# A per-sample mixed 1x1 convolution with residual: x loaded in runs of 16 KB and multiplied on 32-row tiles

## The chip, the cores and the metric

One core of a Trainium2 chip runs the whole program. The metric is the device time of one execution in microseconds (us), the median of several runs. The profile is one execution, recorded by the hardware; its span covers the instructions of the core.

## The reference

For each of 128 samples a small network turns a row of `cond` into eight attention weights; these mix eight 64x64 matrices and eight bias vectors, and the sample's own matrix is applied to its 64 channels of 1024 values. The input is added.

```python
h = gelu(cond @ W0 + b0)
h = gelu(h @ W1 + b1)
att = softmax(h @ W2 + b2)                        # (128, 8)
agg_w = einsum('bk,koi->boi', att, weight)        # (128, 64, 64)
agg_b = att @ bias_k                              # (128, 64)
out = x + einsum('boi,bih->boh', agg_w, x) + agg_b[:, :, None]
```

x and the output are (128, 64, 1024) in float32, 33.55 MB each.

## The kernel before

**Layout.** The 128 samples are taken eight at a time (EIGHTS = 16 such groups, n), and each eight as two quads (j). A partition is one sample of the quad and one pair of channels: `(t q)`, t of 4 samples, q of 32 pairs. It holds for each j the two channels (r) of its pair, 2 x 1024 values, which lie together in memory: 8 KB a run. `ring` has 10 slots of 2 MB (16 KB a partition). The output leaves from the same slot in the same layout.

**Queues.** SP issues the loads (lines 138 to 149). Load n waits, from n = 10 on, until the store of slot n - 10 has landed. Load 0 is split in two, and `w1` and `w2` go between. ACT issues the other small loads (lines 195 to 201) and the 16 stores (line 224), each after the second quad of its slot has been written by DVE and ACT; at its end it waits for the last ten stores.

**Prologue.** PE, ACT and DVE compute the attention. DVE multiplies it with a mask (line 254, `att_blocks`); PE mixes the weights of all samples with 16 matmuls on 32-row tiles (line 329), in two halves that fill the eight PSUM banks; DVE transposes them into `blocks` (lines 270 and 273) and adds 1 on the diagonal for the residual (line 279, first for the eight quads up to `SOON`, then for the rest). DVE also writes `bias_mixed` (line 264).

**A step** is one quad (32 steps, g). POOL masks its weight blocks so that each pair of samples in 64 partitions has a block-diagonal matrix (`stage_blocks`, line 175, two multiplies) and copies x from the ring into `staged_x` (`stage_x`, line 169). Both go to one of PAIR = 2 buffers, so POOL waits for `multiplied` of two steps earlier. PE (lines 334 to 349, a hardware loop over pairs of steps) waits for both and for the PSUM banks (`straight_free`, `crossed_free`), then issues 8 matmuls: 2 half rows of 512 columns, 2 channels ri that accumulate, 2 halves i of the partitions, each a tile of 64 rows x 128 columns. The output rows of a sample come out in the order that lets DVE write half of them to the partitions they are on ("straight", line 286) and ACT the other half across the halves ("crossed", line 219). Each adds its bias on the way from PSUM to the ring. Every queue works in the order of its program; only semaphores tie them.

Of the kernel before, what the change touches and what calls it, by code (L numbers as in the profile page):

```python
# [5 lines left out]
def cond_resid_kernel(nc, x, cond, w0, b0, w1, b1, w2, b2, weight, bias_k, out):  # L6
# [15 lines left out]
    EIGHTS = QUADS // 2  # L22
# [7 lines left out]
    assert TG * TO * C == 2 * BANK and 2 * TR == NB and PAIR * 2 * HB == NB  # L30
# [3 lines left out]

    x_eights = x.rearrange("(n j t) (q r) h -> n (t q) j (r h)", j=2, t=T, r=2)
# [3 lines left out]
    with ctx:  # L39
# [15 lines left out]
        att_blocks = sb("att_blocks", [P, TG, T, QUADS])  # L55
# [11 lines left out]
        eyes = sb("eyes", [P, Q])  # L67
# [27 lines left out]
        first_quad_in = sem("first_quad_in")  # L95
# [19 lines left out]
        def mixed_weights(z, ri):  # L115

            return psum.rearrange("p (z t o q i) -> p z i t o q", z=2, t=TR, o=2 * TO, i=2)[:, z, ri, :, :, :]

        def block_places(z, ri):

            return blocks.rearrange("p n i r (t z q) -> p z i t q r n", t=TR, z=2)[:, z, ri, :, :, :, :]
# [4 lines left out]
        def out_row(g, i, r):  # L126

            k = g % PAIR * 2 + i
            return psum[half(r), k * H:(k + 1) * H]

        def slot(n):
            return ring[:, n % SLOTS, :, :, :].rearrange("p j r h -> p j (r h)")

        def place(g, i, r):

            return ring[half(i), g // 2 % SLOTS, g % 2, r, :]
# [14 lines left out]
        def gpsimd_program(pool):  # L151
# [228 lines left out]
```

## Time and profile before

| | us |
|---|---|
| median of 3 runs | 164.69 (164.62 to 164.77) |
| the profiled execution | 164.92 |
| its span | 163.4 |
| PE busy | 122.7 |
| POOL busy | 99.1 |
| DVE busy | 95.7 |
| ACT busy | 74.5 |

HBM reads are 33.89 MB and writes 33.55 MB, 413 GB/s over the span. The profile divides the span into 40 slices and gives for each the mean busy share of the 16 DMA engines and what they moved; it also has the packets of each queue, the waits of each engine by who ended them, and the instructions grouped by line. A matmul of float32 is recorded as two records, each with its own weight load (PEld). L345 means line 345 of the kernel.

### The profile page before, as it was taken

The numbers are of one execution on the slowest core, as the hardware profiler recorded it, in microseconds if no ns is written. First come the engines' busy times: TensorE is split into PE (matmuls) and PEld (weight loads), VectorE is DVE, ScalarE is ACT, GpSimd is POOL, SyncE is SP. The second block draws the span as 40 slices with busy tenths as digits, with TensorE's granted clock in tenths as the row PEclk, the third lists the DMA queues.
The fourth block names the chain that finished last, engine by engine and source line by source line (L and its number), as shares of the span: only waits on it lengthen the run. The fifth ranks groups of instructions, "written<-read, shape, count | busy, mean of one in ns | idle before, by whom it ended". The sixth has DMA issues, their size and how long they took to land.

```text
span 163.4 us, 1633 instructions
## 1 busy us (share of the span) xinstructions
PE 122.7 (75%) x562; PEld 60.9 (37%) x562; DVE 95.7 (59%) x88; ACT 74.5 (46%) x70; POOL 99.1 (61%) x104
## 2 busy tenths in 40 slices
PE   0469304999999999999999999999999999200000
PEld 0246202444444454444545444444545454000000
DVE  2016992077776677776777766777767777600000
ACT  0350000066765666655676655767556666500000
POOL 1016208088888788888888887888888883000000
PEclk9999955699999999999999999999999999955555
DMA  5999999999999999999999999999999999999995
GB/s 167 398 392 423 423 425 421 417 423 421 425 431 427 425 429 427 425 423 427 431 425 429 427 423 429 431 423 429 431 421 429 433 421 429 431 423 429 431 425 213
DMA packets 9465, 67.47 MB, mean 413 GB/s; under 512 B 756, under 2 KB 1270, under 8 KB 1270
## 3 DMA queue, kind: packets, MB, share of 16 engines
q1 hardware_dynamic: 4656, 33.63, 49.8%
q10 hardware_dynamic: 4806, 33.82, 49.1%
q14 instruction: 3, 0.02, 0.0%
HBM read 33.89 MB, written 33.55 MB: 413 GB/s over the span
## 4 chain that ended last, share of the span: by engine, by line
PE 73%; DVE 7%; DMA 3%; POOL 2%; ACT 1%; issue 1%; DVEq 0%; POOLq 0%
PE psum L345 69%; DMA cond_sb<-in_cond_dram 3%; DVE blocks L270 2%; DVE blocks L273 2%; DVE ring L286 2%; POOL staged_blocks L175 2%; PE psum L329 1%; ACT L209 1%; PE psum L315 1%; PE psum L303 0%; PE psum L299 0%; PE psum L297 0%; PE psum L301 0%; DVE blocks L279 0%; PE psum L310 0%
## 5 line engine op out<-in xcount | busy, mean ns | idle before, releaser
L345 PE MATMUL psum<-staged_x,staged_blocks 64*128 64x512 f32 x512 | 113.0, 601 | 9.1 <-POOL staged_blocks L175 9.1
L286 DVE TENSOR_SCALAR ring<-psum,bias_mixed 64x1024 f32<-64x1024 f32 x64 | 82.1, 1283 | 34.9 <-PE psum L345 34.4
L219 ACT ACTIVATE ring<-psum,bias_mixed 64x1024 f32<-64x1024 f32 x64 | 71.0, 1110 | 59.6 <-PE psum L345 59.2
L345 PEld LDWEIGHTS psum<-staged_x,staged_blocks 64*128 64x128 f32 x512 | 54.2, 190 | 67.7 <-issue 67.7
L169 POOL COPY staged_x<-ring 128x2048 f32<-128x2048 f32 x32 | 60.4, 1889 | 2.1 <-DVE att_blocks L254 2.1
L175 POOL TENSOR_SCALAR staged_blocks<-blocks,sample_mask 128x128 f32<-128x128 f32 x64 | 39.1, 623 | 24.6 <-PE psum L345 17.8
L158 POOL COPY bias_wide<-bias_sets 8x128 f32<-8x128 f32 x2 | 0.5, 281 | 9.6 <-DMA bias_sets<-in_L_cond_bias_k_dram 9.6
L293 PE MATMUL psum<-identity,cond_sb 128*128 128x128 f32 x1 | 0.5, 477 | 6.3 <-DMA cond_sb<-in_cond_dram 6.3
L329 PE MATMUL psum<-wsets,att_blocks 32*128 32x256 f32 x32 | 4.1, 631 | 0.0
L270 DVE STREAM_TRANSPOSE blocks<-psum 128x1024 f32<-128x1024 f32 x2 | 3.7, 1910 | 0.2 <-PE psum L329 0.2
L273 DVE STREAM_TRANSPOSE blocks<-psum 128x1024 f32<-128x1024 f32 x2 | 3.6, 1865 | 0.0
L204 ACT ACT_TABLE_LOAD x1 | 1.3, 1283 | 4.2 <-issue 4.2
L329 PEld LDWEIGHTS psum<-wsets,att_blocks 32*128 32x128 f32 x32 | 2.7, 321 | 0.8 <-DVE bias_mixed L264 0.7
L240 DVE COPY cond_t<-psum 128x128 f32<-128x128 f32 x1 | 0.3, 292 | 4.6 <-PE psum L293 4.6
L293 PEld LDWEIGHTS psum<-identity,cond_sb 128*128 128x128 f32 x1 | 0.2, 183 | 6.3 <-DMA cond_sb<-in_cond_dram 6.3
L279 DVE TENSOR_TENSOR blocks<-blocks,eyes 128x512 f32<-128x512 f32 (+1 forms) x2 | 2.4, 1222 | 0.1
L243 DVE TENSOR_REDUCE neg_max<-psum 128x1 f32<-128x8 f32 x1 | 0.2, 168 | 3.6 <-PE psum L307 3.6
L264 DVE COPY bias_mixed<-psum 32x32 f32<-32x32 f32 x8 | 1.5, 187 | 0.8 <-PE psum L315 0.7
L310 PE MATMUL psum<-identity,att 128*128 128x128 f32 x1 | 0.5, 474 | 1.5 <-DVE att L248 1.5
L204 ACT ACTIVATE h_t<-psum 128x128 f32<-128x128 f32 x1 | 0.3, 278 | 2.8 <-PE psum L299 2.8
L315 PE MATMUL psum<-att_t,bias_wide 8*128 8x128 f32 x4 | 1.2, 456 | 0.4 <-DVE att_t L252 0.4
L209 ACT ACT_TABLE_LOAD x1 | 1.3, 1283 | 0.0
(31 smaller groups left out, 12.6 us busy)
## 6 DMA issues: line engine op xcount, KB each, us to landing
out_dram<-ring ACTq DMA_DIRECT2D x16, 2048.0 KB, 26.4
ring<-in_x_dram SPq DMA_DIRECT2D x15, 2048.0 KB, 23.2
ring<-in_x_dram SPq DMA_DIRECT2D x2, 1024.0 KB, 6.3
wsets<-in_L_cond_weight_dram ACTq DMA_DIRECT2D x1, 128.0 KB, 8.5
cond_sb<-in_cond_dram ACTq DMA_DIRECT2D x1, 64.0 KB, 5.5
w_sb<-in_L_cond_W_dram SPq DMA_DIRECT2D x1, 64.0 KB
w_sb<-in_L_cond_W_dram ACTq DMA_DIRECT2D x1, 64.0 KB
b_sb<-in_L_cond_b_dram ACTq DMA_DIRECT2D x2, 0.5 KB
```

Source lines behind the costliest of these rows:

```text
L169: nc.gpsimd.tensor_copy(staged_x[:, g % PAIR, :, :], ring[:, g // 2 % SLOTS, g % 2, :, :]).then_inc(x_staged, 1)
L175: last = nc.gpsimd.tensor_scalar(staged_blocks[:, g % PAIR, :, :, u, :].rearrange("p a e q -> p (a e) q"), blocks[:, g, :, :, :].rearrange ...
L204: nc.scalar.activation(h1_t[:], h1_ps, ACT.Gelu).then_inc(h1_ready, 1)
L209: nc.scalar.activation(exps[:], logits_ps, ACT.Exp, bias=neg_max[:], accum_out=exp_sum[:]).then_inc(exps_ready, 1)
L219: last = nc.scalar.activation(place(g, i, 1 - i), out_row(g, i, 1 - i), ACT.Identity, bias=bias_mixed[half(1 - i), 1, g:g + 1])
L270: nc.vector.transpose(block_places(0, ri), mixed_weights(0, ri)).then_inc(transposed, 1)
L273: nc.vector.transpose(block_places(1, ri), mixed_weights(1, ri)).then_inc(transposed, 1)
L279: nc.vector.tensor_tensor(out=same, in0=same, in1=eyes[:].unsqueeze(1).unsqueeze(1) .to_broadcast([P, few.stop - few.start, 2, Q]), op=ALU ...
L286: last = nc.vector.tensor_scalar(place(g, i, i), out_row(g, i, i), bias_mixed[half(i), 0, g:g + 1], None, ALU.add)
L315: last = nc.tensor.matmul(bias_ps[:, r, :], bias_wide[:, r, :, :].rearrange("k t q -> k (t q)"), att_t[:], start=True, stop=True)
L329: last = nc.tensor.matmul(psum[:, k * TO * C:(k + 1) * TO * C], att_blocks[rows, g, :, :].rearrange("p w n -> p (w n)"), wsets[rows, :], s ...
L345: last = nc.tensor.matmul(psum[:, k * H + b * BANK:k * H + (b + 1) * BANK], staged_blocks[half(i), p, ri, :, :, :].rearrange("p e u q -> p ...
```

## The change

A partition now stands for one of eight samples and four neighbouring channels: `(w s)`, w of 8 samples, s of 16 fours. Its slot is one run of 16 KB (four channels r of 1024). Stores keep the old layout in memory: two runs of 8 KB, for which the weight blocks are arranged so that outputs land on the right partitions. A step is no longer a quad with whole rows but all eight samples with half a row (512 columns): 16 matmuls on tiles of 32 rows x 128 columns, four channels accumulating. Both steps of a slot use the same weight blocks, so the odd step copies the staged ones instead of masking again. DVE's eviction becomes a tensor_tensor with the bias broadcast from SBUF, over two banks at a time; ACT's is four instructions of 512 where there were two of 1024. The mask product is written in four parts, and the transposes are eight of 512 elements. POOL waits for both halves of slot 0 before its first copy. The weights and masks are permuted to fit.

```diff
-    x_eights = x.rearrange("(n j t) (q r) h -> n (t q) j (r h)", j=2, t=T, r=2)
+    x_eights = x.rearrange("(n w) (s r) h -> n (w s) r h", w=W, r=4)
     out_eights = out.rearrange("(n j t) (q r) h -> n (t q) j (r h)", j=2, t=T, r=2)
...
-        ring = sb("ring", [P, SLOTS, 2, 2, H])
-
-        blocks = sb("blocks", [P, QUADS, 2, 2, Q])
-
-
-        staged_x = sb("staged_x", [P, PAIR, 2, H])
-        staged_blocks = sb("staged_blocks", [P, PAIR, 2, 2, 2, Q])
+        ring = sb("ring", [P, SLOTS, 4, H])
+
+        blocks = sb("blocks", [P, 4, 2, Q, EIGHTS])
+
+
+        staged_x = sb("staged_x", [P, PAIR, 4, BANK])
+        staged_blocks = sb("staged_blocks", [P, PAIR, 4, 2, 2, Q])
...
-                    sp.dma_start(slot(0)[:, 0, :], x_eights[0, :, 0, :]).then_inc(first_quad_in, 16)
+                    sp.dma_start(slot(0)[:, 0:2, :], x_eights[0, :, 0:2, :]).then_inc(first_rows_in, 16)
...
-                    sp.dma_start(slot(0)[:, 1, :], x_eights[0, :, 1, :]).then_inc(x_in[0], 16)
+                    sp.dma_start(slot(0)[:, 2:4, :], x_eights[0, :, 2:4, :]).then_inc(x_in[0], 16)
...
             def stage_x(g):
+                n = g // HB
                 if g == 0:
-                    pool.wait_ge(first_quad_in, 16)
-                else:
-                    pool.wait_ge(x_in[g // 2 % SLOTS], 16 * (g // 2 // SLOTS + 1))
+                    pool.wait_ge(first_rows_in, 16)
+                pool.wait_ge(x_in[n % SLOTS], 16 * (n // SLOTS + 1))
                 if g >= PAIR:
                     pool.wait_ge(multiplied, g - PAIR + 1)
-                nc.gpsimd.tensor_copy(staged_x[:, g % PAIR, :, :], ring[:, g // 2 % SLOTS, g % 2, :, :]).then_inc(x_staged, 1)
+                nc.gpsimd.tensor_copy(staged_x[:, g % PAIR, :, :], slot(n)[:, :, columns(g)]).then_inc(x_staged, 1)
 
             def stage_blocks(g):
                 if g >= PAIR:
                     pool.wait_ge(multiplied, g - PAIR + 1)
-                for u in range(2):
-                    last = nc.gpsimd.tensor_scalar(staged_blocks[:, g % PAIR, :, :, u, :].rearrange("p a e q -> p (a e) q"),
-                                                   blocks[:, g, :, :, :].rearrange("p a e q -> p (a e) q"),
-                                                   sample_mask[:, u:u + 1], None, ALU.mult)
+                if g > 0:
+
+                    pool.wait_ge(blocks_staged, g)
+                if g % HB == 0:
+                    for u in range(2):
+                        last = nc.gpsimd.tensor_scalar(staged_blocks[:, 0, :, :, u, :].rearrange("p a e q -> p (a e) q"),
+                                                       blocks[:, :, :, :, g // HB].rearrange("p a e q -> p (a e) q"),
+                                                       sample_mask[:, u:u + 1], None, ALU.mult)
+                else:
+                    last = nc.gpsimd.tensor_copy(staged_blocks[:, 1, :, :, :, :].rearrange("p a e u q -> p (a e u q)"),
+                                                 staged_blocks[:, 0, :, :, :, :].rearrange("p a e u q -> p (a e u q)"))
                 last.then_inc(blocks_staged, 1)
 
 
-            pool.wait_ge(att_blocked, 1)
+            pool.wait_ge(att_blocked, 2)
...
-                    for i in range(2):
-                        last = nc.scalar.activation(place(g, i, 1 - i), out_row(g, i, 1 - i), ACT.Identity,
-                                                    bias=bias_mixed[half(1 - i), 1, g:g + 1])
+                    for j in range(2):
+                        for i in range(2):
+                            last = nc.scalar.activation(out_rows(g)[half(i), j, 1 - i, :], step_banks(g)[half(1 - i), i, j, :],
+                                                        ACT.Identity, bias=bias_mixed[half(1 - i), 1, 2 * n + j:2 * n + j + 1])
...
             dve.wait_ge(mask_ready, 1)
-            nc.vector.tensor_tensor(out=att_blocks[:].rearrange("p g w n -> p w g n"),
...
+
+            for z in range(2):
+                for u in range(2):
+                    last = nc.vector.tensor_tensor(out=att_blocks[:, z, u, :, :, :],
...
             dve.wait_ge(first_mixed, 1)
-            for ri in range(2):
+            for ri in range(4):
                 nc.vector.transpose(block_places(0, ri), mixed_weights(0, ri)).then_inc(transposed, 1)
             dve.wait_ge(second_mixed, 1)
-            for ri in range(2):
+            for ri in range(4):
                 nc.vector.transpose(block_places(1, ri), mixed_weights(1, ri)).then_inc(transposed, 1)
...
-            for few in (slice(0, SOON), slice(SOON, QUADS)):
...
+            for few in (slice(0, SOON // HB), slice(SOON // HB, EIGHTS)):
+                for e in range(2):
+                    same = blocks[:, :, :, :, few].rearrange("p i r q n -> p (i r) q n")[:, 4 * e:4 * e + 4:3, e::2, :]
...
                 for i in range(2):
-                    last = nc.vector.tensor_scalar(place(g, i, i), out_row(g, i, i), bias_mixed[half(i), 0, g:g + 1], None,
-                                                   ALU.add)
+                    last = nc.vector.tensor_tensor(out=out_rows(g)[half(i), :, i, :], in0=step_banks(g)[half(i), i, :, :],
+                                                   in1=bias_mixed[half(i), 0, 2 * n:2 * n + 2].unsqueeze(2)
+                                                   .to_broadcast([C, 2, BANK]), op=ALU.add)
                 last.then_inc(straight_free, 1)
...
-                    for b in range(HB):
-                        for ri in range(2):
-
-                            for i in range(2):
-                                k = p * 2 + i
-                                last = nc.tensor.matmul(psum[:, k * H + b * BANK:k * H + (b + 1) * BANK],
-                                                        staged_blocks[half(i), p, ri, :, :, :].rearrange("p e u q -> p (e u q)"),
-                                                        staged_x[half(i), p, ri, b * BANK:(b + 1) * BANK],
-                                                        start=ri == 0, stop=ri == 1)
+                    for ri in range(4):
+
+                        for d in range(TR):
+                            last = nc.tensor.matmul(step_banks(p)[:, d % 2, d // 2, :],
+                                                    staged_blocks[quarter(d), p, ri, :, :, :].rearrange("p e u q -> p (e u q)"),
+                                                    staged_x[quarter(d), p, ri, :], start=ri == 0, stop=ri == 3)
                     last.then_inc(multiplied, 1)
```

## Rows read from the trace of the kernel before

**Rows 1.** Page, part 2: DMA busy tenths and GB/s in 40 slices.

```profile
DMA  5999999999999999999999999999999999999995
GB/s 167 398 392 423 423 425 421 417 423 421 425 431 427 425 429 427 425 423 427 431 425 429 427 423 429 431 423 429 431 421 429 433 421 429 431 423 429 431 425 213
```

**Rows 2.** Page, part 3: queue (q1 loads, q10 stores), packets, MB, share.

```profile
q1 hardware_dynamic: 4656, 33.63, 49.8%
q10 hardware_dynamic: 4806, 33.82, 49.1%
```

**Rows 3.** Waits: who waited for whom, us in total, times, longest.

```profile
SPq L149 <- DMA out_dram<-ring: 73.9, 6, 26.0
...
POOL staged_blocks L175 <- PE psum L345: 17.8, 30, 4.9
```

**Rows 4.** Stretches: length, busy us per engine, PEclk, DMA share, GB/s.

```profile
60.00:80.00 20.00, 20.00 (x95) 9.85 (x94) 15.04 (x12) 13.31 (x12) 17.27 (x19) 1.00 1.01 425
...
145.00:150.00 5.00, 0.00 (x0) 0.00 (x0) 0.00 (x0) 0.00 (x0) 0.00 (x0) 0.50 1.01 429
```

**Rows 5.** Instructions on the ring tile, line 224: durations, first and last start.

```profile
L224 ACTq DMA_DIRECT2D out_dram<-ring x16: 373/378/425, 38.8 to 142.7; - x16
```

**Rows 6.** DMA view of 145 to 160 us, stores alone: packets and queue.

```profile
DMA packets 832, 6.42 MB, mean 428 GB/s; under 512 B 48, under 2 KB 48, under 8 KB 48
...
q10 hardware_dynamic: 832, 6.42, 101.1%
```

**Rows 7.** DMA view of 0 to 12 us: the ACT queue.

```profile
q10 hardware_dynamic: 454, 0.27, 7.5%
```

**Rows 8.** DMA view of 60 to 90 us: both queues.

```profile
q1 hardware_dynamic: 829, 6.40, 50.6%
q10 hardware_dynamic: 827, 6.38, 50.3%
```

**Rows 9.** Timeline of one step: start us, us, instruction, idle before.

```profile
91.61 2.23 ACT L219 ACTIVATE ring<-psum,bias_mixed 64x1024 f32<-64x1024 f32 x2 [1.20 <-PE psum L345]
91.61 2.58 DVE L286 TENSOR_SCALAR ring<-psum,bias_mixed 64x1024 f32<-64x1024 f32 x2 [0.85 <-PE psum L345]
91.67 1.18 POOL L175 TENSOR_SCALAR staged_blocks<-blocks,sample_mask 128x128 f32<-128x128 f32 x2 [0.42 <-PE psum L345]
...
92.80 1.89 POOL L169 COPY staged_x<-ring 128x2048 f32<-128x2048 f32 x1
...
94.76 0.33 PEld L345 LDWEIGHTS psum<-staged_x,staged_blocks 64*128 64x128 f32 x4 [0.53 <-issue]
```

**Rows 10.** Groups by line and shape: busy us, mean ns, idle before.

```profile
L345 PE MATMUL psum<-staged_x,staged_blocks 64*128 64x512 f32 x512 | 113.0, 601 | 9.1 <-POOL staged_blocks L175 9.1
...
L169 POOL COPY staged_x<-ring 128x2048 f32<-128x2048 f32 x32 | 60.4, 1889 | 2.1 <-DVE att_blocks L254 2.1
...
L329 PE MATMUL psum<-wsets,att_blocks 32*128 32x256 f32 x32 | 4.1, 631 | 0.0
L270 DVE STREAM_TRANSPOSE blocks<-psum 128x1024 f32<-128x1024 f32 x2 | 3.7, 1910 | 0.2 <-PE psum L329 0.2
...
L329 PEld LDWEIGHTS psum<-wsets,att_blocks 32*128 32x128 f32 x32 | 2.7, 321 | 0.8 <-DVE bias_mixed L264 0.7
L279 DVE TENSOR_TENSOR blocks<-blocks,eyes 128x1536 f32<-128x1536 f32 x1 | 1.8, 1751 | 0.0
...
L279 DVE TENSOR_TENSOR blocks<-blocks,eyes 128x512 f32<-128x512 f32 x1 | 0.7, 693 | 0.1
...
L158 POOL COPY bias_wide<-bias_sets 8x128 f32<-8x128 f32 x2 | 0.5, 281 | 9.6 <-DMA bias_sets<-in_L_cond_bias_k_dram 9.6
...
L204 ACT ACTIVATE h_t<-psum 128x128 f32<-128x128 f32 x1 | 0.3, 278 | 2.8 <-PE psum L299 2.8
```

**Rows 11.** Timeline of the prologue's end: DVE's adds and POOL's first multiplies.

```profile
23.32 2.36 DVE L279 TENSOR_TENSOR blocks<-blocks,eyes 128x512 f32<-128x512 f32 x2
24.20 3.69 POOL L175 TENSOR_SCALAR staged_blocks<-blocks,sample_mask 128x128 f32<-128x128 f32 x4 [6.79 <-DVE blocks L279]
```

More of the change, by code:

```diff
@@ L21, in cond_resid_kernel @@
     QUADS = B // T
-    EIGHTS = QUADS // 2
+    S = C // 4
+    W = P // S
+    EIGHTS = B // W
+    STEPS = EIGHTS * HB
     SLOTS = 10
@@ L115, in mixed_weights, with quarter, columns, step_banks @@
         def mixed_weights(z, ri):
-            return psum.rearrange("p (z t o q i) -> p z i t o q", z=2, t=TR, o=2 * TO, i=2)[:, z, ri, :, :, :]
+            return psum.rearrange("p (z a s i) -> p z i a s", z=2, s=2 * S, i=4)[:, z, ri, :, :]
         def block_places(z, ri):
-            return blocks.rearrange("p n i r (t z q) -> p z i t q r n", t=TR, z=2)[:, z, ri, :, :, :, :]
+            return blocks.rearrange("p i r q n -> p i (r q n)").rearrange("p i (a t z f) -> p z i t a f", a=TO, t=TR, z=2)[
+                :, z, ri, :, :, :]
         def half(i):
             return slice(i * C, (i + 1) * C)
-        def out_row(g, i, r):
-            k = g % PAIR * 2 + i
-            return psum[half(r), k * H:(k + 1) * H]
+        def quarter(d):
+            return slice(d * Q, (d + 1) * Q)
+        def columns(g):
+            return slice(g % HB * BANK, (g % HB + 1) * BANK)
+        def step_banks(g):
+            return psum.rearrange("p (g i j h) -> p g i j h", g=PAIR, i=2, j=2)[:, g % PAIR, :, :, :]
         def slot(n):
-            return ring[:, n % SLOTS, :, :, :].rearrange("p j r h -> p j (r h)")
-        def place(g, i, r):
-            return ring[half(i), g // 2 % SLOTS, g % 2, r, :]
+            return ring[:, n % SLOTS, :, :]
+        def out_rows(g):
+            return slot(g // HB).rearrange("p (j r) h -> p j r h", j=2)[:, :, :, columns(g)]
         def sync_program(sp):
@@ L187, in gpsimd_program @@
                 stage_blocks(g)
-            for g in range(PAIR, QUADS):
+            for g in range(PAIR, STEPS):
                 if g == SOON:
@@ L199, in scalar_program @@
             act.dma_start(b2_sb[:], b2.rearrange("(a k) -> a k", a=1)).then_inc(w2_in, 16)
-            act.dma_start(wsets[:], weight.rearrange("k (g o) i a -> g k (o i a)", g=TR * TG)).then_inc(wsets_in, 16)
+            act.dma_start(wsets[:], weight.rearrange("k (o g r) i a -> g k o (r i a)", g=TR * TG, r=2)).then_inc(wsets_in, 16)
             act.dma_start(bias_sets[:], bias_k).then_inc(bias_sets_in, 16)
@@ L320, in tensor_program @@
             pe.wait_ge(wsets_in, 16)
-            pe.wait_ge(att_blocked, 1)
-            for g in range(TG):
-                if g == TG // 2:
+            for z in range(2):
+                if z == 1:
                     last.then_inc(first_mixed, 1)
                     pe.wait_ge(bias_ready, 1)
-                for t in range(TR):
-                    rows = slice(t * Q, (t + 1) * Q)
-                    k = g // 2 * TR * 2 + t * 2 + g % 2
-                    last = nc.tensor.matmul(psum[:, k * TO * C:(k + 1) * TO * C],
-                                            att_blocks[rows, g, :, :].rearrange("p w n -> p (w n)"), wsets[rows, :],
-                                            start=True, stop=True)
+                pe.wait_ge(att_blocked, z + 1)
+                for u in range(2):
+                    for t in range(TR):
+                        last = nc.tensor.matmul(bank(z * TR + t, BANK).rearrange("p (a u c) -> p u a c", a=TO, u=2)[:, u, :, :],
+                                                att_blocks[quarter(t), z, u, :, :, :].rearrange("p d e n -> p (d e n)"),
+                                                wsets[quarter(t), :].rearrange("p (o r i) -> p r o i", o=2, r=2),
+                                                start=True, stop=True)
             last.then_inc(second_mixed, 1)
-            with pe.Fori(0, QUADS // PAIR) as m:
+            with pe.Fori(0, STEPS // PAIR) as m:
                 for p in range(PAIR):
```

40 lines of the change are left out of this document (21 added, 19 removed).

## Prediction

> **What bounds the kernel now.** I read the busy share of the DMA engines over the span first. It is full from the second slice to the last but one, and so are the GB/s [rows 1]. In single stretches the share is 1.01 both with PE, DVE and POOL at work and, at 145 to 150 us, when no engine does anything [rows 4]. The two queues take 49.8% and 49.1% of 16 engines' time, 98.9% together [rows 2]. So the DMA engines set the end, although the chain of waits runs mostly through PE: PE, DVE and ACT are through 20 us earlier. The last store is issued at 142.7 us [rows 5]; what follows is stores that wait their turn. SP waits 73.9 us in all for stores to land before it may reuse a ring slot [rows 3], which is the same limit seen from the loads.
>
> **How much the engines may lose.** A store of 2.1 MB alone takes 4.9 us at the 429 GB/s of [rows 4]; with an estimated 2 us from issue to first byte and from last byte to landing, a store issued at S ends at S + 6.9. With S = 142.7 that would be 149.6, against a span of 163.4: some 13.8 us of cover. Stores are issued 6.93 us apart ((142.7 - 38.8)/15, [rows 5]); such a pair of steps may grow by about 0.9 us before the last store sets the end. The profiled execution took 164.92 us, 1.5 us over its span and 0.23 us over the median of the runs.
>
> **The loads (the one edit on the path).** Fifteen of the sixteen 2 MB loads become 128 runs of 16 KB in place of 256 of 8 KB; slot 0 stays at 8 KB. That is 15 x 128 = 1920 packets fewer, 120 on each of 16 engines. The price of a packet beyond its bytes: with stores alone, 832 packets of which 48 are semaphore writes (the small ones) take 101.1% of 16 x 15 us, so 784 large ones take 309 ns each and follow each other every 306 ns [rows 6]. The small transfers of the start (454 packets of the ACT queue, 0.27 MB, 7.5% of 16 x 12 us = 14.4 us) take 32 ns for 595 bytes each [rows 7]. The line through both has 0.0365 ns per byte and 10 ns fixed. Since 3 of the 309 ns already overlap the next packet, I count 7 to 8 ns: 120 x 7.5 ns = 0.9 us saved. Bounds: zero, if the queue cuts 16 KB runs again or the fixed part is hidden in full, and 1.25 us (120 x 10.4). 
>
> **Order of loads and stores.** With both queues full they moved 829 and 827 packets in 30 us [rows 8], so they alternate by packet. Loads of 16 KB would then get two thirds while both wait. The total doesn't change: at the first store (38.8 us) about 15.5 of the 21 MB that fit the ring are in (423 GB/s, [rows 1]); store 0 at a third of 427 GB/s lands near 54 us, when 1 to 2 MB of loads are still queued, so load 10 is issued before the queue is dry. Nothing is gained or lost.
>
> **PE.** A step was 8 matmuls of 64 rows x 512 columns (16 records, two row tiles side by side: 512 records in 113.0 us, 0.44 us for a pair [rows 10]). It becomes 16 matmuls of 32 x 512, four side by side: 32 records, 8 rounds of four. If four overlap as two do, a step stays at 3.46 us. The nearest rows are the weight mixing, 32-row tiles with 256 columns: 32 records in 4.1 us of busy time, their 32 weight loads in 2.7 us, 0.085 us each [rows 10]. Four loads then take 0.34 us, under the 0.43 us of a round, so loads would hide. Low end 3.43 us a step, high end 6.9 us, if the 0.51 us that four records of half the columns took (4.1/8) is streaming without more overlap; I take 3.5, because those 4.1 us hold two starts from an empty array. 32 x 0.04 us = 1.3 us, covered.
>
> **POOL (the tightest cover).** Staging of a step begins 0.06 us after the matmuls that free the buffer (91.61 and 91.67), takes 1.18 us for the weight blocks and 1.89 us for x, ends at 94.69, and PE's next weight loads start at 94.76 [rows 9]. Their 0.21 us rhythm would have put them at 94.44, so staging has next to no slack (0.05 us) against PE; its 0.4 us of idle time per step is the wait for PE. After the change an odd step has one copy of 512 elements: at 0.84 ns an element and 0.17 us fixed (from 1889 ns for 2048 and 281 ns for 128 elements, [rows 10]) 0.6 us, which is 0.6 less than now. An even step has two masked multiplies of 256 elements, reading at a step of 64 bytes where they read contiguous ones. Call one a; it was 0.60 for 128. Low end 0.60 (all fixed), high end 1.20 (all per element). With the copy's 0.84 ns for the 128 more it is 0.71; something for the stride makes it 0.8, and this I take, nearest the copy's slope. A pair of steps is then 6.93 + (2 x 0.8 - 1.18 - 0.05) + 0.1 for the restart of PE, some 7.4 us; 15 pairs move the last store by 7 us, to about 150. Covered. The x copy (four runs of 512 for two of 1024) stays at 1.89. The new waits on its own semaphore cost about 0.05 us each; only POOL's queue stands behind them.
>
> **Evictions.** DVE: tensor_tensor of 64x1024 for tensor_scalar. By 693 ns for 512 and 1751 for 1536 elements [rows 10] 1.22 us each, now 1.28. ACT: four of 512 for two of 1024; from 278 ns (128) and 1110 (1024, the 2.23 us for two in [rows 9]) 0.64 each, 2.55 us a step, 0.3 more than now. Both fit in 3.46 us; PE asks for the banks one step later, 0.8 us of cover.
>
> **The prologue.** Transposes: 8 of 512 elements for 4 of 1024 at 1.91 us [rows 10]; 0 to +1.1 us (0.14 fixed each). The mask product becomes four, ready 0.4 us later, still ahead of PE. The first diagonal add shrinks from 0.69 to 2 x 0.3 us, the second from 1.75 to 2 x 0.56. POOL waits for both halves of slot 0, landed long before. PE starts 0 to 1.5 us later, I take 0.7; stores have 10 us before the loads run out of ring. Covered, and added to S: 150.4, ending at 157.3.
>
> **Sum.** 164.92 - 0.9 = 164.0 against its own execution, and 164.69 - 0.9 = 163.8 us against the median. About 0.2% (0.33 us) is what a measurement can tell from no change.
>
> **Rivals.**
> 1. *The packets cost the same per byte.* Runs are cut to 8 KB, or the fixed part is hidden: 164.7. For it: the 3 ns overlap. Against: 32 ns for 595 bytes.
> 2. *POOL becomes the bound.* The strided multiply decides, from a = 0.97 on (a pair at 7.7 us, with the 0.7 us later start). At a = 1.2 a pair is 8.2 us, S = 142.7 + 0.7 + 15 x 1.27 = 162.5, span 169.4, time 170.9; at 1.1, 167.9. For it: no slack in staging today, 602 ns for 128 elements is far over the copy's price, so the per-element part may be large. Against: the copy's slope. The Trainium skill (GPSIMD Engine Reference, Performance pitfalls for Q7 kernels) has reads with a step over 8 bytes cost half as much again per element (2.9 cycles for 1.9). No row shows such a read; as an estimate by that page the 256 elements would add 0.4 us to what 128 cost, a = 1.02, just over the edge.
> 3. *PE: four row tiles don't overlap fully.* From 3.84 us a step on it sets the end; every 0.1 us beyond adds 3.2 us. At the high end, 6.9 us, S is 253.5 and the time 262. For it: 0.51 us for four records of 256 columns. Against: the two restarts within them. The Trainium skill (TensorE: Matmul & The Clock Gate, Part 3) has 3.07 times for four row tiles of 32 x 512; by that page alone, an estimate, a step is 4.5 us and the time about 185.
> 4. *DVE holds POOL back.* The eviction now reads its bias as a second tensor from SBUF. In the prologue POOL's first multiplies beside DVE's add of two SBUF tensors took 3.69 us for four, with 2.4 normal [rows 11]. If the eviction did that, a pair would need 6.0 of POOL and 4.9 of DVE one after the other, 10.9 us, and the time some 211 us. Against: here the other operand is in PSUM.
>
> **How the numbers follow.** Forecast 0.50; rival 1 0.17; rival 2 0.21; rival 3 0.06; rival 4 0.06. Rival 2 starts at no loss, so 0.01 of it is faster. Faster 0.51, same 0.17, slower 0.32. Predicted 163.8. The forecast's own range is 163.3 to 164.4. The whole range runs from 163.2 (1.25 us and a calmer tail) to 169.0 (a = 1.14); left out are rivals 3 and 4, 0.05 of rival 2 and 0.02 below.
>
> **What would show it.** Load queue: 1920 packets fewer and a share about 0.5 points of 49.8 lower, GB/s near 430 while both queues run; with no packets fewer, rival 1. The masked multiply's mean under 0.97 us; stores issued under 7.7 us apart and the last before 155 us; DMA share 1.0 to the last slice. A DMA share that falls below 1 after 60 us, with PE waiting for POOL, is rival 2 or 4 (4 if the x copy also stretches beyond 1.89 us); PE waiting for nothing and steps over 3.9 us is rival 3. The forecast is wrong if the last store comes after 155 us or if packets of 16 KB take more than twice 309 ns.

## The result and the profile after

| | before | after |
|---|---|---|
| median, us | 164.75 (164.62 to 164.88) | 171.26 (170.76 to 171.70) |
| profiled span, us | 163.4 | 169.8 |
| last store issued, us | 142.7 | 163.3 |

The change made the kernel slower: ratio 1.0393, 95% interval 1.0378 to 1.0407. The forecast was 163.8 with a range up to 169.0.

The page of the changed kernel: the busy tenths of POOL and of the DMA engines with their GB/s, then the two queues (q1 loads), as [rows 1, 2] had them.

```profile
POOL 1000725249696978879696969696969687786000
...
DMA  5999999999999999999999999999999999593938
GB/s 183 409 416 403 432 432 428 428 421 432 409 446 417 421 440 426 421 432 415 446 415 448 407 426 448 426 434 413 425 426 428 425 425 426 237 407 127 401 143 351
...
q10 hardware_dynamic: 4934, 33.82, 47.5%
q1 hardware_dynamic: 2736, 33.63, 47.1%
```

The loads take 1920 packets fewer, as worked out. The DMA engines are full up to the 34th slice and then have holes: every second slice is short of work. Before they were full to the end.

The groups by line and shape, against [rows 10], and the waits of PE:

```profile
L373 PE MATMUL psum<-staged_x,staged_blocks 32*128 32x512 f32 x1024 | 116.5, 602 | 20.2 <-POOL staged_x L181 13.4 <-POOL staged_blocks L191 6.7
L239 ACT ACTIVATE ring<-psum,bias_mixed 64x512 f32<-64x512 f32 x128 | 87.3, 682 | 63.9 <-PE psum L373 62.6
L314 DVE TENSOR_TENSOR ring<-psum,bias_mixed 64x1024 f32<-64x1024 f32 x64 | 78.2, 1222 | 56.4 <-PE psum L373 56.0
L181 POOL COPY staged_x<-ring 128x2048 f32<-128x2048 f32 x32 | 60.4, 1890 | 0.0
...
L191 POOL TENSOR_SCALAR staged_blocks<-blocks,sample_mask 128x256 f32<-128x256 f32 x32 | 36.8, 1159 | 32.4 <-PE psum L373 27.2 <-DVE blocks L305 5.2
L195 POOL COPY staged_blocks<-staged_blocks 128x512 f32<-128x512 f32 x16 | 9.8, 612 | 0.1
```

```profile
PE psum L373 <- POOL staged_x L181: 13.4, 15, 1.0
```

The masked multiply takes 1.16 us on the mean, where 0.8 was taken and 0.97 was the point from which it decides. PE now waits for POOL 15 times, once a pair of steps, 0.9 us each. The timeline of one pair shows it, beside [rows 9]:

```profile
92.74 2.77 ACT L239 ACTIVATE ring<-psum,bias_mixed 64x512 f32<-64x512 f32 x4 [1.83 <-PE psum L373]
92.80 2.26 POOL L191 TENSOR_SCALAR staged_blocks<-blocks,sample_mask 128x256 f32<-128x256 f32 x2 [1.55 <-PE psum L373]
...
95.02 1.88 POOL L181 COPY staged_x<-ring 128x2048 f32<-128x2048 f32 x1
...
96.84 0.61 POOL L195 COPY staged_blocks<-staged_blocks 128x512 f32<-128x512 f32 x1
96.97 0.34 PEld L373 LDWEIGHTS psum<-staged_x,staged_blocks 32*128 32x128 f32 x8 [1.68 <-issue]
97.00 7.15 PE L373 MATMUL psum<-staged_x,staged_blocks 32*128 32x512 f32 x64 [0.88 <-POOL staged_x L181]
97.40 1.89 POOL L181 COPY staged_x<-ring 128x2048 f32<-128x2048 f32 x1
97.50 0.23 PEld L373 LDWEIGHTS psum<-staged_x,staged_blocks 32*128 32x128 f32 x4 [0.20 <-issue]
97.93 0.23 PEld L373 LDWEIGHTS psum<-staged_x,staged_blocks 32*128 32x128 f32 x4 [0.20 <-issue]
```

From 92.80 to 96.90 POOL stages the even step, 4.1 us against the 3.4 that PE needs for a step; PE then runs two steps in 7.15 us and waits again. POOL in turn is idle for 1.55 us before each even step, since its buffer isn't free. Its work is too long in one step of two, while in total it would fit: 60.4 + 36.8 + 9.8 = 107.0 us, or 6.7 us a pair, is less than the 6.93 at which the stores were issued before. It is more than POOL had then, (60.4 + 39.1)/16 = 6.2 us a pair, by [rows 10] and this row of the kernel before:

```profile
L175 POOL TENSOR_SCALAR staged_blocks<-blocks,sample_mask 128x128 f32<-128x128 f32 x64 | 39.1, 623 | 24.6 <-PE psum L345 17.8 <-DVE blocks L279 6.8
```

The stores of the changed kernel (the line that answers to [rows 5]):

```profile
L244 ACTq DMA_DIRECT2D out_dram<-ring x16: 373/378/425, 42.7 to 163.3; - x16
```

They start 3.9 us later and are (163.3 - 42.7)/15 = 8.04 us apart, 1.11 more than before: 3.9 + 15 x 1.11 = 20.6 us, which is how much later the last one is issued. The last store then takes 6.5 us to the end of the span, for which 6.9 had been estimated.

### The profile page after: what moved, and what is told of

Its sections match the earlier page's. It is cut to its first block, busy times and chain, and to the rows that moved or that the text cites. A ratio compares the mean times of both kernels' runs of the same rounds, so it can differ in the third digit from the quotient of the medians.

```text
span 169.8 us, 2744 instructions
## 1 busy us (share of the span) xinstructions
PE 126.3 (74%) x1074; PEld 65.2 (38%) x1074; DVE 89.0 (52%) x97; ACT 90.8 (53%) x134; POOL 105.6 (62%) x88
## 4 chain that ended last, share of the span: by engine, by line
PE 40%; POOL 38%; issue 13%; DVE 3%; ACT 2%; POOLq 0%; DVEq 0%
PE psum L373 39%; POOL staged_blocks L191 21%; POOL staged_x L181 16%; ACT ring L239 2%; DVE blocks L294 1%; DVE blocks L297 1%; PE psum L358 1%; PE psum L344 1%; DVE blocks L305 0%; POOL bias_wide L170 0%; POOL identity L166 0%; POOLq L180 0%; POOL identity L164 0%; POOLq L166 0%; POOLq L178 0%
## 5 line engine op out<-in xcount | busy, mean ns | idle before, releaser
L373 PE MATMUL psum<-staged_x,staged_blocks 32*128 32x512 f32 x1024 | 116.5, 602 | 20.2 <-POOL staged_x L181 13.4
L239 ACT ACTIVATE ring<-psum,bias_mixed 64x512 f32<-64x512 f32 x128 | 87.3, 682 | 63.9 <-PE psum L373 62.6
L314 DVE TENSOR_TENSOR ring<-psum,bias_mixed 64x1024 f32<-64x1024 f32 x64 | 78.2, 1222 | 56.4 <-PE psum L373 56.0
L373 PEld LDWEIGHTS psum<-staged_x,staged_blocks 32*128 32x128 f32 x1024 | 58.4, 188 | 78.1 <-issue 78.1
L181 POOL COPY staged_x<-ring 128x2048 f32<-128x2048 f32 x32 | 60.4, 1890 | 0.0
L191 POOL TENSOR_SCALAR staged_blocks<-blocks,sample_mask 128x256 f32<-128x256 f32 x32 | 36.8, 1159 | 32.4 <-PE psum L373 27.2
L195 POOL COPY staged_blocks<-staged_blocks 128x512 f32<-128x512 f32 x16 | 9.8, 612 | 0.1
L344 PEld LDWEIGHTS psum<-att_t,bias_wide 8*128 8x128 f32 x4 | 0.9, 318 | 6.0 <-issue 6.0
L294 DVE STREAM_TRANSPOSE blocks<-psum 128x512 f32<-128x512 f32 x4 | 2.5, 684 | 0.2 <-PE psum L358 0.2
L297 DVE STREAM_TRANSPOSE blocks<-psum 128x512 f32<-128x512 f32 x4 | 2.5, 674 | 0.0
L223 ACT ACTIVATE h_t<-psum 128x128 f32<-128x128 f32 x1 | 0.3, 277 | 3.2 <-PE psum L328 3.2
```

What stands on the lines that cost most here:

```text
L181: nc.gpsimd.tensor_copy(staged_x[:, g % PAIR, :, :], slot(n)[:, :, columns(g)]).then_inc(x_staged, 1)
L191: last = nc.gpsimd.tensor_scalar(staged_blocks[:, 0, :, :, u, :].rearrange("p a e q -> p (a e) q"), blocks[:, :, :, :, g // HB].rearrange( ...
L195: last = nc.gpsimd.tensor_copy(staged_blocks[:, 1, :, :, :, :].rearrange("p a e u q -> p (a e u q)"), staged_blocks[:, 0, :, :, :, :].rear ...
L223: nc.scalar.activation(h1_t[:], h1_ps, ACT.Gelu).then_inc(h1_ready, 1)
L239: last = nc.scalar.activation(out_rows(g)[half(i), j, 1 - i, :], step_banks(g)[half(1 - i), i, j, :], ACT.Identity, bias=bias_mixed[half(1 ...
L294: nc.vector.transpose(block_places(0, ri), mixed_weights(0, ri)).then_inc(transposed, 1)
```

## The experiments

### One masked multiply left out (e1_one_mask)

```diff
-                    for u in range(2):
+                    for u in range(2 if g == 0 else 1):
                         last = nc.gpsimd.tensor_scalar(
```

> The changed kernel, but from step 2 on an even step does only one of its two masked multiplies (the other sample's half of the staged blocks keeps its values from step 0, so part of the weights is wrong). Staging of an even step falls from 2 x 1.145 + 1.89 to 1.145 + 1.89 = 3.03 us, under the 3.43 us of a step. Theory (POOL's masked multiply sets the cadence, the start is 3.9 us later): stores 6.9 us apart, last store issued at 42.7 + 15 x 6.93 = 147 us, the DMA engines are full to the end, time 163.5 to 164.2. Rival (PE with four row tiles, or DVE's second SBUF operand): stores stay near 8 us apart, time near 171.

```profile
L244 ACTq DMA_DIRECT2D out_dram<-ring x16: 372/378/426, 41.8 to 145.7; - x16
```

```profile
DMA  5999999999999999999999999999999999999991
```

Stores are (145.7 - 41.8)/15 = 6.93 us apart, the old pace, on the new tiles and with the new evictions. So POOL's staging with two multiplies sets the cadence, and neither PE's four row tiles nor DVE's second operand do. The time of its one execution was 166.14 us, though, not 163.5 to 164.2: with the DMA engines as the bound again, the changed kernel is still slower than the old one. That is taken up below.

### The multiply reads neighbouring elements (e2_contiguous)

```diff
-                                                       blocks[:, :, :, :, g // HB].rearrange("p a e q -> p (a e) q"),
+                                                       blocks[:].rearrange("p i r q n -> p (i r q n)")[:, 256 * (g // HB):256 * (g // HB) + 256]
+                                                       .rearrange("p (a q) -> p a q", a=8),
...
-            pool.wait_ge(blocks_ready, 1)
+            pool.wait_ge(blocks_ready, 2)
```

> The changed kernel, but the masked multiplies read 256 neighbouring elements of the blocks in place of 256 at a step of 64 bytes (so the weights are wrong), and the first one waits for both diagonal adds. If the price is per element: mean stays 1.13 to 1.16 us, pair of steps 8.0 us, time 171 to 172 (the added wait costs up to 1 us at the start). If the stride is the price: mean 0.71 to 0.9 us, pair 7.2 to 7.6 us, time 164 to 166.

```profile
L191 POOL TENSOR_SCALAR staged_blocks<-blocks,sample_mask 128x256 f32<-128x256 f32 x32 | 29.2, 926 | 32.7 <-PE psum L374 26.6 <-DVE blocks L306 6.1
```

```profile
L245 ACTq DMA_DIRECT2D out_dram<-ring x16: 373/378/425, 42.8 to 156.8; - x16
```

Neither pure case holds: 0.93 us a multiply, between the two expectations and just over the second. The stores are 7.60 us apart, the last at 156.8, and the time of its one execution 166.12 us, just over the range for the pure stride. The stride costs 0.22 us of the 1.15; the rest of what I missed is the price per element.

### Prices of POOL's instructions (e6_prices)

Added after POOL's last step (`flat` is the blocks as one row of 4096, `tall` the same as 256 elements at a step of 64 bytes, `to` is `staged_x`, `m` the mask; one of each form is shown):

```diff
+            pool.wait_ge(multiplied, STEPS)
+            nc.gpsimd.tensor_scalar(to[:, 0:128], flat[:, 0:128], m, None, ALU.mult)
+            nc.gpsimd.tensor_scalar(to[:, 256:512], flat[:, 0:256], m, None, ALU.mult)
+            nc.gpsimd.tensor_scalar(to[:, 768:1280], flat[:, 0:512], m, None, ALU.mult)
+            nc.gpsimd.tensor_scalar(to[:, 1280:1536], flat[:, 0:512].rearrange("p (a b) -> p a b", b=2)[:, :, 0], m, None, ALU.mult)
+            nc.gpsimd.tensor_scalar(to[:, 1792:2048], flat[:, 0:1024].rearrange("p (a b) -> p a b", b=4)[:, :, 0], m, None, ALU.mult)
+            nc.gpsimd.tensor_scalar(to[:, 2304:2560], tall[:, 0:256, 0], m, None, ALU.mult)
+            nc.gpsimd.tensor_copy(to[:, 2816:3072], flat[:, 0:256])
+            nc.gpsimd.tensor_copy(to[:, 3328:3584], tall[:, 0:256, 0])
```

> The changed kernel with 15 more POOL instructions after its last step, which cost nothing on the path (171.3): multiplies by the mask of 128, 256 and 512 neighbouring elements, of 256 at a step of 8, 16 and 64 bytes, and copies of 256 at a step of 4 and 64 bytes. From 0.60 us for 128 before and 0.90 to 0.93 for 256 contiguous in the last run: some 2.3 ns an element and 0.3 us fixed, so 512 takes 1.5 us. If the price of the stride sets in over 8 bytes: 256 at 8 bytes 0.9, at 16 and 64 bytes 1.12. If it is a matter of 16-byte lines: 1.12 from 16 bytes on too; if it grows with the step, 64 bytes costs more than 16. Copies: 0.39 contiguous, 0.6 with the stride.

The timeline of POOL (start, duration), in that order; L218 to L222 read neighbouring elements, L223 at 8 bytes, L225 at 16, L227 at 64, L229 is the plain copy and L231 the copy at 64 bytes:

```profile
161.49 0.61 POOL L219 TENSOR_SCALAR staged_x<-blocks,sample_mask 128x128 f32<-128x128 f32 x1
162.07 0.93 POOL L220 TENSOR_SCALAR staged_x<-blocks,sample_mask 128x256 f32<-128x256 f32 x1
...
163.87 1.57 POOL L222 TENSOR_SCALAR staged_x<-blocks,sample_mask 128x512 f32<-128x512 f32 x1
165.41 0.94 POOL L223 TENSOR_SCALAR staged_x<-blocks,sample_mask 128x256 f32<-128x256 f32 x1
...
167.23 1.16 POOL L225 TENSOR_SCALAR staged_x<-blocks,sample_mask 128x256 f32<-128x256 f32 x1
...
169.50 1.14 POOL L227 TENSOR_SCALAR staged_x<-blocks,sample_mask 128x256 f32<-128x256 f32 x1
...
171.69 0.41 POOL L229 COPY staged_x<-blocks 128x256 f32<-128x256 f32 x1
...
172.38 0.62 POOL L231 COPY staged_x<-blocks 128x256 f32<-128x256 f32 x1
```

0.61, 0.93 and 1.57 us for 128, 256 and 512 elements lie on a line: (1.57 - 0.61)/384 = 2.5 ns an element and 0.29 us fixed. A masked multiply costs three times as much per element as a copy, whose slope I had used. A step of 8 bytes costs nothing to speak of, 16 bytes 0.23 us for 256 elements and 64 bytes no more than that; a copy loses as much (0.21 us). The Trainium skill (GPSIMD Engine Reference, Performance pitfalls for Q7 kernels) says that reads with a step of over 8 bytes cost about 2.9 cycles an element in place of 1.9. The trace agrees on where the price steps up and by how much: one cycle at that page's 1.2 GHz is, as an estimate, 0.21 us for 256 elements, and 0.22 was measured. It does not agree on the level: 2.5 ns an element for neighbouring ones is 3.0 such cycles, and here the measurement decides. That I expected the fifteen instructions to cost nothing was wrong: the last began at 172.92 us, long after the last store had been issued at 163.7, and the time was 175.39 us (one execution).

### Loads 1 to 3 in runs of 8 KB (e5_first_halves)

```diff
+    SPLIT = (1, 2, 3)
...
-                    sp.dma_start(slot(n), x_eights[n]).then_inc(x_in[n % SLOTS], 16)
+                    if n in SPLIT:
+                        sp.dma_start(slot(n)[:, 0:2, :], x_eights[n, :, 0:2, :]).then_inc(x_in[n % SLOTS], 16)
+                        sp.dma_start(slot(n)[:, 2:4, :], x_eights[n, :, 2:4, :]).then_inc(x_in[n % SLOTS], 16)
+                    else:
+                        sp.dma_start(slot(n), x_eights[n]).then_inc(x_in[n % SLOTS], 16)
```

> The changed kernel with loads 1 to 3 each as two DMAs of 8 KB runs, all later ones in runs of 16 KB. Theory (each small packet of the ACT queue waits for one packet of the loads, so 24 of them per DMA engine lose 24 x 0.3 us to the longer packets): bias_sets is used near 11 us in place of 18.2, PE's first step of the loop starts 3 to 6 us earlier, the first store is issued at 37 to 40 us in place of 42.7, pairs stay at 8.04 us, time 166.5 to 168.5. Rival (the start is off the path, only the cadence counts): 171.3.

```profile
L249 ACTq DMA_DIRECT2D out_dram<-ring x16: 372/378/425, 39.0 to 159.6; - x16
```

```profile
14.11 0.51 POOL L175 COPY bias_wide<-bias_sets 8x128 f32<-8x128 f32 x2 [12.66 <-DMA bias_sets<-in_L_cond_bias_k_dram]
```

The pace stays at 8.04 us, the first store leaves 3.7 us earlier, and the time is 167.48 us (ratio to before 1.0149, 1.0128 to 1.0170), 3.8 less than the changed kernel's. So the later start was on the path, once the cadence was. `bias_sets` is used at 14.1 us, not at 11: part of the delay isn't the runs' length.

### The mixing weights in short runs, in the kernel before (e12_short_weights)

```diff
-            act.dma_start(wsets[:], weight.rearrange("k (g o) i a -> g k (o i a)", g=TR * TG)).then_inc(wsets_in, 16)
+            act.dma_start(wsets[:], weight.rearrange("k (o g r) i a -> g k o (r i a)", g=TR * TG, r=2)).then_inc(wsets_in, 16)
```

> The kernel before with the mixing weights loaded in 256 runs of 512 bytes for 128 of 1 KB (in the order of the changed kernel, so the mixed weights are wrong). 8 packets more on each DMA engine, some 10 ns each: under 0.1 us, 164.8 to 165.0. Rival (short runs at the start cost the 1.2 us): 165.5 or more.

The time is 164.84 us (ratio 1.0010, 0.9995 to 1.0025): no difference. The timeline of POOL has where the rest of the delay comes from: `bias_sets` is the last of the small transfers, queued behind the mixing weights. The first use of `bias_sets`, in the kernel before, in this one, in e3_loads_alone (below) and in the changed kernel:

```profile
11.04 0.51 POOL L158 COPY bias_wide<-bias_sets 8x128 f32<-8x128 f32 x2 [9.60 <-DMA bias_sets<-in_L_cond_bias_k_dram]
```

```profile
13.52 0.51 POOL L158 COPY bias_wide<-bias_sets 8x128 f32<-8x128 f32 x2 [12.07 <-DMA bias_sets<-in_L_cond_bias_k_dram]
```

```profile
13.03 0.51 POOL L158 COPY bias_wide<-bias_sets 8x128 f32<-8x128 f32 x2 [11.58 <-DMA bias_sets<-in_L_cond_bias_k_dram]
```

```profile
18.20 0.51 POOL L170 COPY bias_wide<-bias_sets 8x128 f32<-8x128 f32 x2 [16.76 <-DMA bias_sets<-in_L_cond_bias_k_dram]
```

Eight more small packets on each DMA engine cost 2.5 us, 0.31 each, the time of one packet of a load. Longer load packets alone cost 2.0 us. Both together cost 7.2, more than their sum of 4.5, since each of the now more numerous small packets waits out a longer one. That the queues take turns packet by packet shows in the DMA view of the changed kernel: from 13 to 15 us each moved 64 packets. As an estimate, a load packet of 16 KB takes 0.62 us (from 15 to 35 us the loads moved 8.57 MB, or 523 such packets, at a share of 100.7% of 16 engines), so the eight added packets cost 8 x 0.62 = 5.0 us beside the 2.0, together 7.0 of the 7.2. The 128 additional packets are a part of the change that I hadn't counted.

### Blocks staged once a slot, without the copy (e4_block_per_slot)

```diff
-                if g % HB == 0:
-                    for u in range(2):
...
+            def stage_blocks(n):
+                if n >= PAIR:
+                    pool.wait_ge(multiplied, HB * (n - PAIR + 1))
+                for u in range(2):
+                    last = nc.gpsimd.tensor_scalar(staged_blocks[:, n % PAIR, :, :, u, :].rearrange("p a e q -> p (a e) q"),
...
+            for g in range(PAIR, STEPS):
+                stage_x(g)
+                if g % HB == 1 and g // HB + 1 < EIGHTS:
+                    if g // HB + 1 == SOON // HB:
+                        pool.wait_ge(blocks_ready, 2)
+                    stage_blocks(g // HB + 1)
...
-            with pe.Fori(0, STEPS // PAIR) as m:
-                for p in range(PAIR):
+            with pe.Fori(0, STEPS // (PAIR * HB)) as m:
+                for p in range(PAIR * HB):
```

> The changed kernel with the staged blocks held per slot and not per step: two buffers that both steps of a slot read, no copy in the odd step, and the next slot's masked multiplies issued between the x copies. POOL then needs 2 x 1.145 + 2 x 1.89 = 6.1 us a pair and may run ahead of PE by most of a pair. Theory: pair 6.9 us, last store near 147 us, DMA full to the end, time 163.3 to 164.0, faster than both. Rival (a loop body of four steps or four row tiles slows PE): stores over 7.7 us apart, over 165.

```profile
L237 ACTq DMA_DIRECT2D out_dram<-ring x16: 373/378/425, 42.5 to 145.5; - x16
```

```profile
DMA  5999999999999999999999999999999999999992
```

The cadence is repaired as expected: 6.87 us a pair, the multiplies still at 1.16 us each, the DMA engines full. The time isn't the expected 163.3 to 164.0 but 165.72 us (ratio 1.0058, 1.0046 to 1.0070), 5.5 less than the changed kernel and still 0.9 more than the kernel before. With e1 this says that the new layout costs something that isn't POOL's.

### The longer loads alone, in the kernel before (e3_loads_alone)

```diff
-    x_eights = x.rearrange("(n j t) (q r) h -> n (t q) j (r h)", j=2, t=T, r=2)
+    x_eights = x.rearrange("(n w) (s r) h -> n (w s) (r h)", w=2 * T, r=4)
...
-                    sp.dma_start(slot(n), x_eights[n]).then_inc(x_in[n % SLOTS], 16)
+                    sp.dma_start(slot(n).rearrange("p j c -> p (j c)"), x_eights[n]).then_inc(x_in[n % SLOTS], 16)
```

> The kernel before, with loads 1 to 15 in runs of 16 KB and nothing else changed (the ring then holds x in another order than the multiplication expects, so the output is wrong; all sizes and instructions are the same). Theory (about 10 ns fixed per packet, 120 packets fewer on each DMA engine): 0.9 to 1.4 us less, 163.3 to 163.8 against 164.7; small transfers of the start land later (bias_sets near 18 us in place of 11) and the first store is issued 4 to 6 us later, without a cost. Rival (the fixed part is hidden): 164.6 to 164.8. Rival (long runs delay the small ones enough to matter): over 165.

164.36 us, ratio 0.9972 (0.9963 to 0.9982): faster, by 0.3%, or 0.5 us, which is half of what I had counted. The small transfers were delayed less than expected: `bias_sets` was used at 13.0 us and not near 18 (loads 1 to 15 are long, but the two halves of load 0, which go first, are not), and the first store left at 39.0, 0.2 us later and not 4 to 6. The windows of the end have the other half (length, busy us of the five engines, clock, DMA share, GB/s), first of the kernel before:

```profile
160.00:161.00 1.00, 0.00 (x0) 0.00 (x0) 0.00 (x0) 0.00 (x0) 0.00 (x0) 0.50 1.04 442
161.00:162.00 1.00, 0.00 (x0) 0.00 (x0) 0.00 (x0) 0.00 (x0) 0.00 (x0) 0.50 0.32 131
162.00:163.00 1.00, 0.00 (x0) 0.00 (x0) 0.00 (x0) 0.00 (x0) 0.00 (x0) 0.50 0.06 25
```

and of e3_loads_alone:

```profile
160.00:161.00 1.00, 0.00 (x0) 0.00 (x0) 0.00 (x0) 0.00 (x0) 0.00 (x0) 0.50 0.49 205
161.00:162.00 1.00, 0.00 (x0) 0.00 (x0) 0.00 (x0) 0.00 (x0) 0.00 (x0) 0.50 0.06 25
162.00:163.00 1.00, 0.00 (x0) 0.00 (x0) 0.00 (x0) 0.00 (x0) 0.00 (x0) 0.50 0.04 16
```

Between 160 and 163 us the engines were busy for 1.42 us of their mean before and for 0.59 here: 0.83 us less work, close to the 0.9 of the prediction. But a share of 0.06 is what one engine of sixteen gives when it is busy alone: one DMA engine is over 1 us later than most, and it sets the end. That it gained less than the mean is what the times say (0.5 us); the two traces here, of executions 0.2 us apart, don't measure it. The same run bears out what the prediction said of the order of packets: from 44 to 54 us each queue moved 189 packets, the loads 2.77 MB and the stores 1.55, and the time didn't suffer.

### The new layout with loads of 8 KB (e7_slot_8kb)

e4_block_per_slot with `SPLIT = tuple(range(1, EIGHTS))` and the diff of e5_first_halves.

> e4_block_per_slot with every load as two DMAs in runs of 8 KB: the new layout and tiles without the longer runs. If the longer runs save 7 ns a packet: 0.3 to 0.9 us slower than e4 (165.7), 166.0 to 166.6. If they cost something at the end (the DMA engine that ends last): the same as e4 or faster.

166.16 us, ratio 1.0069 (1.0053 to 1.0086). Against e4 the longer runs would save some 0.2 to 0.4 us, but the two intervals of the ratio (e4: 1.0046 to 1.0070) overlap, so this pair alone doesn't show it; in the kernel before they saved 0.5. With the same runs of 8 KB the new layout costs 0.9 to 1.4 us over the kernel before.

### A longer loop body on PE (e9_before_long_loop)

```diff
-            with pe.Fori(0, QUADS // PAIR) as m:
-                for p in range(PAIR):
+            with pe.Fori(0, QUADS // (2 * PAIR)) as m:
+                for s in range(2 * PAIR):
+                    p = s % PAIR
```

> The kernel before with a loop body of four steps in place of two on PE (64 matmuls of 64 rows x 512 columns twice over, as many instructions per turn as the changed kernel has), nothing else. Theory (the longer body makes PE fetch instructions by one more DMA packet of 16 KB that takes 1.07 us on one DMA engine, and that engine ends last): such a packet appears near 35 us, the last engine ends 1 us later, time 165.6 to 166.0 against 164.8. Rival (the packet goes to an engine with room, or doesn't come): 164.6 to 165.0.

164.92 us, ratio 0.9999 (0.9989 to 1.0009). Such a packet of instructions comes, but near 99 us and not near 35, 1.0 us long, and the time doesn't move. A longer body is not enough.

### Twice as many matmuls, and twice as many evictions (e10_more_matmuls, e11_more_evictions)

```diff
-                    for b in range(HB):
+                    for b in range(2 * HB):
...
-                                last = nc.tensor.matmul(psum[:, k * H + b * BANK:k * H + (b + 1) * BANK],
+                                c = BANK // 2
+                                last = nc.tensor.matmul(psum[:, k * H + b * c:k * H + (b + 1) * c],
                                                         staged_blocks[half(i), p, ri, :, :, :].rearrange("p e u q -> p (e u q)"),
-                                                        staged_x[half(i), p, ri, b * BANK:(b + 1) * BANK],
+                                                        staged_x[half(i), p, ri, b * c:(b + 1) * c],
```

> The kernel before with each matmul of 512 columns cut into two of 256: the same work on the same tiles, 32 records of PE a step as in the changed kernel. PE keeps its cadence or loses a little, under cover. Theory (what the new layout costs with DMA as the bound, 1.2 us between the kernel before and e7_slot_8kb, comes with the number of PE's instructions, through one DMA engine that ends last): 165.6 to 166.3, the last engine 1 us later behind the others. Rival (it doesn't): 164.7 to 165.1.

```diff
-                        last = nc.scalar.activation(place(g, i, 1 - i), out_row(g, i, 1 - i), ACT.Identity,
-                                                    bias=bias_mixed[half(1 - i), 1, g:g + 1])
+                        for b in range(HB):
+                            cols = slice(b * BANK, (b + 1) * BANK)
+                            last = nc.scalar.activation(place(g, i, 1 - i)[:, cols], out_row(g, i, 1 - i)[:, cols], ACT.Identity,
+                                                        bias=bias_mixed[half(1 - i), 1, g:g + 1])
```

> The kernel before with ACT's evictions as four of 512 elements for two of 1024, as in the changed kernel. Theory (the cost comes with ACT's instructions): 165.5 or more. Rival: 164.7 to 165.1. Stores leave at 142.7 to 143.2 in both.

The evictions do nothing: 164.76 us, ratio 1.0005 (0.9995 to 1.0015). The matmuls do: 165.83 us, ratio 1.0061 (1.0049 to 1.0073), 1.1 us for the same work, the same bytes and the same pace (6.95 us a pair). Stores, the DMA view of 30 to 40 us, and the end:

```profile
L224 ACTq DMA_DIRECT2D out_dram<-ring x16: 373/378/441, 38.2 to 142.5; - x16
```

```profile
q1 hardware_dynamic: 543, 4.19, 100.9%
q8 instruction: 1, 0.02, 0.7%
```

```profile
160.00:161.00 1.00, 0.00 (x0) 0.00 (x0) 0.00 (x0) 0.00 (x0) 0.00 (x0) 0.50 1.00 426
161.00:162.00 1.00, 0.00 (x0) 0.00 (x0) 0.00 (x0) 0.00 (x0) 0.00 (x0) 0.50 0.53 221
162.00:163.00 1.00, 0.00 (x0) 0.00 (x0) 0.00 (x0) 0.00 (x0) 0.00 (x0) 0.50 0.16 66
163.00:164.00 1.00, 0.00 (x0) 0.00 (x0) 0.00 (x0) 0.00 (x0) 0.00 (x0) 0.50 0.06 25
```

The mean work of the sixteen engines in this tail is only 0.3 us more than before, but data still moves after 163 us, where it had ended before 163, so the last engine is over 1 us later. One packet of instructions (0.7% of 16 x 10 us is 1.1 us) comes at 34 us, and one such packet comes between 30 and 37 us in the changed kernel and in all its variants, while the kernel before has none. What this shows: twice the matmul instructions cost 1.1 us, and the last data moves that much later. That it comes from the fetching of PE's instructions, from this packet and on the engine that ends last, was argued from the sizes (1.1 us of one engine, 1.1 us of time) and not shown: in e9 a packet of the same size cost nothing, which fits if it went to another engine, and the trace doesn't say which engine a packet was on.

## Why the prediction was wrong

**What bounds the kernel, and the cover.** Right. The kernel before was bound by its DMA engines, the last store had slack, and the changed kernel, with its last store at 163.3, left the bound. The edge lay a little above the 155 us of the prediction: e2_contiguous, with the last store at 156.8, still has its time within 0.4 us of the variants whose last store leaves at 145.5 to 145.7.

**The step that failed: "something for the stride makes it 0.8, and this I take, nearest the copy's slope".** The masked multiply of 256 elements took 1.15 us (the median; 1.16 on the mean). The term is mis-sized in two parts: 2.5 ns an element where the copy's 0.84 was taken (0.21 us), and 0.22 us for the stride where 0.09 was. The copy is another instruction, and the multiply's 602 ns for 128 elements against the copy's 281 already said so; I put that in the rival and not in the sum. The measured value lay near the high end of 1.20, which came from plain doubling. This term alone moves the prediction's own sum to 142.7 + 0.7 + 15 x 1.17 + 8.4 = 169.4 us, out of its range: the step that said "Covered" rested on it.

**Rival 2 was what happened**, with its mechanism, its place and its formula: at a = 1.15 a pair is 8.1 us by it, and 8.04 was measured. What it lacked was the start.

**The prologue: "PE starts 0 to 1.5 us later, I take 0.7".** PE's first step began at 30.6 us in place of 27.0, and the first store left 3.9 us later. The prediction said that with the alternation of packets nothing is gained or lost; that held for loads and stores, not for the small transfers of the other queue, which wait for one load packet each. The mixing weights in 256 runs were not counted at all. Transposes went the other way: 0.68 us for 512 elements, 5.0 us in all where four of 1024 took 7.3, while a cost had been forecast. With a = 1.15 and 3.9 us, the prediction's own formula gives 142.7 + 3.9 + 15 x 1.17 + 8.4 = 172.6 against 171.3 measured; the excess is the pair at 8.04 for 8.10 and the tail of 6.5 for 6.9.

**The loads: "120 x 7.5 ns = 0.9 us saved".** In the last 3 us the mean work of the DMA engines was 0.83 us less, close to the term; the time of the kernel before with these loads fell by 0.5 (0.3 to 0.6). One engine ends late and sets the end; that it gained less than the mean fits both, and was not measured by itself. Rival 1 is excluded.

**PE: rival 3.** Excluded: two steps take 7.15 us of PE, 3.6 each with the restart, where 3.5 was taken, and weight loads come in fours every 0.43 us, the old round; the estimate of 4.5 us a step isn't borne out. But the prediction costed the doubled number of matmul instructions at their time on PE alone. Even with POOL repaired the forecast of 163.8 wasn't to be had: e4 reached 165.7, and the doubled matmuls, which cost 1.1 us in the kernel before, are the only part of the new layout that I found to cost as much; that they do so in the new layout too was not tested.

**DVE: rival 4.** Excluded: the x copy stays at 1.89 us, the eviction at 1.22 us as worked out. ACT's four evictions take 2.77 us where 2.55 was taken, under cover, and cost nothing in e11.

## What to carry to other kernels

Average slack is not slack: POOL's 6.7 us of work a pair of steps would have fitted into the old pace of 6.93, yet it became the bound, because the change put more of the work into one step of two (4.1 us against PE's 3.4) while only two buffers let it run ahead. With the multiplies set between the x copies and the copy of the blocks gone, in e4, the old pace came back. Price an instruction by rows of its own kind, and where there is only one row, take the doubled cost as the likely one until a second size is measured. When a transfer of one queue gets longer packets, count the small packets of the other queue that must get through it: each waits for one.

## What the runs showed that I had not expected

The end of a kernel that fills all 16 DMA engines is set by the latest of them: in the last 2 us of the kernel before, the DMA share falls from 1.04 to 0.32 and 0.06, and work taken off all engines shortened the time by only part of it (0.83 us of mean work, 0.5 us of time). The number of matmul instructions reaches that end, by a path that stays open: the same matmuls cut in two cost 1.1 us while PE had 20 us to spare. And the small transfers of the start pay 0.31 us for each packet on an engine while loads of 8 KB runs are queued beside them (e12), which moved the first use of `bias_sets` from 11.0 to 18.2 us once there were more of them and the loads' packets were twice as long.
